# Layer 3's blocks of the last batch, taken as two halves of its tokens

**Profiler page.** How to read it: one execution, slowest core, us unless ns; L and a number is a source line. 1 busy time by engine, 2 the same in 40 slices (tenths; PEclk the granted TensorE clock), 3 DMA queues, 4 the chain that set the end, 5 groups by cost and what they waited for, 6 DMA issues and landing times.

```text
span 1404.4 us, 25943 instructions
## 1 busy us (share of the span) xinstructions
PE 1225.0 (87%) x9046; PEld 850.3 (61%) x9135; DVE 924.0 (66%) x2497; ACT 828.9 (59%) x1554; POOL 542.3 (39%) x1073
## 2 busy tenths in 40 slices
PE   5988999998999989898998987798888888788887
PEld 3666667776777757665676654465555545545554
DVE  2666766665554549766576789867859596776531
ACT  4656555554555436544565645568677776767761
POOL 4222253655333365655443271123423321323232
PEclk7999999999999999998999999999999999999998
DMA  5655422225665342312766552201312111111000
GB/s 165 190 174 177 151 76 61 61 78 149 184 179 159 115 127 77 120 31 70 208 192 187 161 167 72 82 14 46 84 46 83 34 44 38 53 54 46 8 9 15
DMA packets 98207, 140.01 MB, mean 100 GB/s; under 512 B 12320, under 2 KB 79520, under 8 KB 98080
## 3 DMA queue, kind: packets, MB, share of 16 engines
q1 hardware_dynamic: 90048, 105.58, 25.2%
q0 software_dynamic: 8032, 32.78, 8.1%
HBM read 65.43 MB, written 22.54 MB: 63 GB/s over the span
## 4 chain that ended last, share of the span: by engine, by line
PE 41%; DVE 22%; ACT 15%; POOL 12%; issue 7%; DMA 2%; another core or an unknown queue 0%; SPq 0%; ACTq 0%; DVEq 0%; POOLq 0%
PE ps L908 11%; DVE neg_max L1528 4%; PE ps L1128 4%; PE ps L1031 3%; PE ps L900 3%; DVE bn L1412 3%; PE ps L950 3%; PE ps L929 3%; ACT q_st L1320 2%; PE ps L916 2%; ACT probs L1308 2%; ACT xn L1265 2%; PE ps L893 2%; POOL rstd L1814 2%; PE ps L1092 2%
## 5 line engine op out<-in xcount | busy, mean ns | idle before, releaser
L1308 ACT ACTIVATE probs<-ps 128x384 f32<-128x384 f32 (+1 forms) x512 | 274.5, 542 | 198.3 <-PE ps L953 70.6
L1528 DVE TENSOR_REDUCE neg_max<-ps 128x2 f32<-128x512 f32 x256 | 173.4, 681 | 123.2 <-PE ps L929 67.3
L1811 POOL TENSOR_SCALAR var_eps<-mv 128x2 f32<-128x2 f32 x112 | 26.6, 237 | 486.7 <-DVE mv L1415 484.6
L929 PE MATMUL ps<-k_st,q_st 96*128 96x256 bf16 (+1 forms) x1024 | 186.1, 263 | 26.8 <-DMA q_st<-parts 12.1
L1525 DVE TENSOR_REDUCE tri<-ps 128x3 f32<-128x384 f32 x256 | 139.8, 550 | 104.4 <-PE ps L932 103.3
L950 PE MATMUL ps<-q_st,k_st 104*128 104x256 bf16 (+1 forms) x1024 | 186.0, 263 | 7.3 <-ACT q_st L1320 4.3
L1320 ACT ACTIVATE q_st<-ps 8x1024 bf16<-8x1024 f32 x128 | 130.2, 1017 | 20.0 <-PE ps L1012 17.0
L1031 PE MATMUL ps<-probs,v 128*32 128x256 f32 (+1 forms) x2048 | 126.6, 365 | 10.8 <-ACT probs L1308 10.3
L929 PEld LDWEIGHTS ps<-k_st,q_st 96*128 96x128 bf16 x1024 | 99.1, 99 | 59.4 <-issue 16.6
L893 PE MATMUL ps<-diag_s,ident_b 128*128 128x512 bf16 x433 | 111.8, 397 | 22.2 <-DVE ring L1739 6.5
L950 PEld LDWEIGHTS ps<-q_st,k_st 104*128 104x128 bf16 x1024 | 93.0, 100 | 59.2 <-issue 19.5
(11 more groups left out here) (255 smaller groups left out, 2673.3 us busy)
## 6 DMA issues: line engine op xcount, KB each, us to landing
k_st<-parts SPq DMA_DIRECT2D x192, 128.0 KB
q_st<-parts SPq DMA_DIRECT2D x192, 128.0 KB
x_rows<-wo SPq DMA_DIRECT2D x10, 768.0 KB, 5.9
ctx_t<-in_ctx_t SPq DMA_DIRECT2D x16, 256.0 KB, 3.3
ring<-x_rows SPq DMA_DIRECT2D x31, 128.0 KB
y_rows<-ring SPq DMA_DIRECT2D x31, 128.0 KB, 2.7
xn_t<-x_rows SPq DMA_DIRECT2D x31, 128.0 KB
y_rows<-vec SPq DMA_DIRECT2D x31, 128.0 KB, 3.2
```

The lines of the kernel that those rows point to most:

```text
L929: last = mm(t[:, c0:c0 + n], head(q_st, r, h, KROWS, j * P, P), head(k_st, r, h, KROWS, 0, n), start=j == 0 or L == 3, stop=L == 3, skip_g ...
L1308: nc.scalar.activation(probs[:, (hg % 2) * HPG + h4, 0:width], tile_of(key)[:, 0:width], ACT.Exp, scale=SCALE).then_inc(*tile_drained(key))
L1528: V.tensor_reduce(neg_max[:, hg, h4, :], tile_of(key).rearrange("p (j t) -> p j t", j=SJ), AX.X, ALU.max, negate=True).then_inc(*tile_drai ...
```

**Starting point.**

| | us |
|---|---|
| median of 3 runs | 1407.6 |
| lowest and highest run | 1404.91, 1412.63 |
| the profiled execution's own time | 1406.12 |
| span of its trace | 1404.4 |
| TensorE busy in the span | 1225.0 (87%) |
| VectorE, ScalarE, GpSimd busy | 924.0, 828.9, 542.3 |
| mean granted clock | 0.971 of full speed |

**Task.**

```python
def _L3_ffn_ref(x, qweights, scales, biases, lora_a, lora_b, ln_gamma, ln_beta):
    ...
    h = x
    for blk in range(3):
        i0, i1 = (2 * blk, 2 * blk + 1)
        y = _qlora_linear(h, qweights[i0], scales[i0], biases[i0], lora_a[i0], lora_b[i0])
        y = _layernorm(y, ln_gamma[blk], ln_beta[blk])
        y = jax.nn.gelu(y, approximate=False)
        y = _qlora_linear(y, qweights[i1], scales[i1], biases[i1], lora_a[i1], lora_b[i1])
        h = y + h
    return h
...
x = x + _L3_ffn_ref(_layernorm(x, axis=-1), L3_ffn_qweights, L3_ffn_scales, ...)
```

**Change tried.** The three blocks of the last batch leave `after_second` and go to a lane of their own for each half of its 256 tokens, `last_half(part, a)`, with steps of 128 tokens. The second half's lane is planned 1.0 us behind the first's, and a block is planned at 11.0 us instead of 23.8. The operations are the same on half the tokens, each half with its own PSUM tile, its own signals, its own four small GpSimd operations and its own store. The fillers ahead of the last batch's transposes change from 3, 18 and 18 to 2 for each half and block. In the diff, "..." marks lines left out.

```diff
@@ -124,12 +124,14 @@
...
-    "block_turn": {(0, 3): 3, (0, 4): 4, (1, 4): 5, (1, 5): 6, (1, 6): 9, (0, 7): 3, (2, 6): 8, (1, 7): 18,
-        (2, 7): 18},
+    "block_turn": {(0, 3): 3, (0, 4): 4, (1, 4): 5, (1, 5): 6, (1, 6): 9, (2, 6): 8},
+    "half_turn": {(0, 0): 2, (0, 1): 2, (1, 0): 2, (1, 1): 2, (2, 0): 2, (2, 1): 2},
+    "half_out": {},
+    "half_h_turn": {},
@@ -530,6 +532,8 @@
 
     t = START[3, b] + TIME[1] + 7.2
     yield from norm(part, "l3f", b, t)
+    if b == B - 1:
+        return
     for n in range(NBLK):
         s = t + NORM[1] + 23.8 * n
         yield s
@@ -554,6 +558,34 @@
     part.store(b)
 
 
+def last_half(part, a):
+
+    t = START[3, B - 1] + TIME[1] + 7.2 + NORM[1] + 1.0 * a
+    for n in range(NBLK):
+        s = t + 11.0 * n
+        yield s
+        part.half_in(n, a)
+        yield s + 1.4
+        part.half_bias(n, a)
+        yield s + 4.2
+        part.half_apply(n, a)
+        yield s + 5.2
+        part.half_turn(n, a)
+        yield s + 5.8
+        part.half_gelu(n, a)
+        yield s + 7.0
+        part.half_out(n, a)
+        yield s + 8.2
+        part.half_add(n, a)
+        if n < NBLK - 1:
+            yield s + 9.2
+            part.half_h_turn(n + 1, a)
+            yield s + 9.8
+            part.half_h_turned(n + 1, a)
+    yield s + 8.4
+    part.half_store(a)
+
+
 def values_load(part, b):
     yield max(START[3, b] - 2.5 * TIME[1], START[3, b - 3] + TIME[1] + 96.0 if 2 < b < 6 else 0.0)
     part.ctx_load(b)
@@ -563,7 +595,7 @@
...
-    lanes += [merge(part, b) for b in range(B)]
+    lanes += [merge(part, b) for b in range(B)] + [last_half(part, a) for a in range(SJ)]
@@ -745,6 +777,11 @@
+
+        LAST = B - 1
+
+        def half(a):
+            return slice(a * P, (a + 1) * P)
@@ -1209,6 +1247,39 @@
                 def block_out(n, b):
                     wait_drained(pe, ("yt", n, b))
                     token_out(("z", n, b), w3[:, 2 * n + 1, :, :], y_set(b)[1])
+
+                def half_product(t, key, act_t, weight, a):
+                    for kt in range(KT):
+                        last = mm(t[:, 0:D], act_t[:, kt, half(a)], weight[:, kt, :], start=kt == 0, stop=kt == KT - 1)
+                    last.then_inc(*tile_filled(key))
+
+                def half_turned(t, key, tok):
+                    for kt in range(KT):
+                        last = nc.tensor.transpose(t[:, kt * P:(kt + 1) * P], tok[:, kt * P:(kt + 1) * P], ident[:, :])
+                    last.then_inc(*tile_filled(key))
+
+                def half_in(n, a):
+                    t = claim(pe, ("y", n, LAST, a))
+                    wait_drained(pe, ("h", n, LAST, a) if n else ("xt", "l3f", LAST))
+                    Part.half_product(t, ("y", n, LAST, a), h_t(LAST), w3[:, 2 * n, :, :], a)
+
+                def half_turn(n, a):
+                    t = claim(pe, ("yt", n, LAST, a))
+                    idle(t, "half_turn", (n, a))
+                    pe.wait_ge(*ln_done.at((("y", n), LAST, a)))
+                    Part.half_turned(t, ("yt", n, LAST, a), y_set(LAST)[0][:, a, :])
+
+                def half_out(n, a):
+                    t = claim(pe, ("z", n, LAST, a))
+                    idle(t, "half_out", (n, a))
+                    wait_drained(pe, ("yt", n, LAST, a))
+                    Part.half_product(t, ("z", n, LAST, a), y_set(LAST)[1], w3[:, 2 * n + 1, :, :], a)
+
+                def half_h_turn(n, a):
+                    t = claim(pe, ("h", n, LAST, a))
+                    idle(t, "half_h_turn", (n, a))
+                    wait_drained(pe, ("z", n - 1, LAST, a))
+                    Part.half_turned(t, ("h", n, LAST, a), h_of(LAST)[:, a, :])
 
 
             program(Part, clock)
@@ -1267,6 +1338,9 @@
 
             normed_order = {n: [] for n in range(3)}
 
+            def half_tile(key):
+                return tile_of(key)[:, 0:KT * P].rearrange("p (k t) -> p k t", t=P)
+
             class Part(Idle):
                 def k_hi(L, b):
                     split_hi("k", L, b)
@@ -1388,6 +1462,25 @@
 
                 def h_turned(n, b):
                     drain(("h", n, b), h_t(b))
+
+                def half_apply(n, a):
+                    act.wait_ge(*ln_shift.at((("y", n, a), LAST)))
+                    y, T = y_set(LAST)[0][:, a, :], LAST * SJ + a
+                    nc.scalar.activation(y, y, ACT.Identity, scale=rstd[:, 0, T:T + 1], bias=shift[:, 0, T:T + 1]).then_inc(
+                        *ln_done.step((("y", n), LAST, a)))
+
+                def half_gelu(n, a):
+                    key = ("yt", n, LAST, a)
+                    wait_filled(act, key)
+                    for kt in range(KT):
+                        done = nc.scalar.activation(y_set(LAST)[1][:, kt, half(a)], half_tile(key)[:, kt, :], ACT.Gelu,
+                                                    scale=col[:, C_G + n, kt:kt + 1], bias=col[:, C_BETA + n, kt:kt + 1])
+                    done.then_inc(*tile_drained(key))
+
+                def half_h_turned(n, a):
+                    key = ("h", n, LAST, a)
+                    wait_filled(act, key)
+                    nc.scalar.activation(h_t(LAST)[:, :, half(a)], half_tile(key), ACT.Copy).then_inc(*tile_drained(key))
 
                 def block_gelu(n, b):
                     wait_filled(act, ("yt", n, b))
@@ -1778,6 +1871,24 @@
                         dve.wait_ge(*x_bias.at(("out", b)))
                     add(("z", n, b), b, x[:, mine(b), :] if n == NBLK - 1 else h_of(b), h_of(b))
 
+                def half_bias(n, a):
+                    key, y, T = ("y", n, LAST, a), y_set(LAST)[0][:, a, :], LAST * SJ + a
+                    wait_filled(dve, key)
+                    V.tensor_tensor(y, tile_of(key)[:, 0:D], vec[:, V_L3B + 2 * n, :], ALU.add).then_inc(*tile_drained(key))
+                    wait_drained(dve, key)
+                    V.bn_stats(bn[:, 0, T, :], y).then_inc(*ln_stats.step((("y", n), LAST, a)))
+                    dve.wait_ge(*ln_stats.at((("y", n), LAST, a)))
+                    V.bn_aggr(mv[:, 0, T, :], bn[:, 0, T, :]).then_inc(*ln_moments.step((("y", n), LAST, a)))
+
+                def half_add(n, a):
+                    key = ("z", n, LAST, a)
+                    dve.wait_ge(*x_bias.at(("f3", n, LAST, a)))
+                    if n == NBLK - 1:
+                        dve.wait_ge(*x_bias.at(("out", LAST, a)))
+                    wait_filled(dve, key)
+                    out = x[:, LAST * SJ + a, :] if n == NBLK - 1 else h_of(LAST)[:, a, :]
+                    V.tensor_tensor(out, tile_of(key)[:, 0:D], h_of(LAST)[:, a, :], ALU.add).then_inc(*tile_drained(key))
+
                 def sign():
                     dve.wait_ge(*load["w3"].at(0))
                     s = w[:, W_L0F, :, :].rearrange("p k n -> p (k n)")
@@ -1805,13 +1916,19 @@
             clear("half", neg_half[:, :], -0.5)
             pool.wait_ge(*const_ready.at("half"))
 
-            def power(p, b, eps):
+            def power(p, b, eps, a=None):
+
                 kind, tiles = kind_of(p), mine(b)
-                pool.wait_ge(*ln_moments.at((p, b, SJ - 1)))
+                if a is None:
+                    pool.wait_ge(*ln_moments.at((p, b, SJ - 1)))
+                else:
+                    tiles = slice(b * SJ + a, b * SJ + a + 1)
+                    pool.wait_ge(*ln_moments.at((p, b, a)))
+                    p = (*p, a)
                 G.tensor_scalar(var_eps[:, kind, tiles], mv[:, kind, tiles, 1], eps, None, ALU.add).then_inc(*ln_var.step((p, b)))
                 G.tensor_scalar(neg_mean[:, kind, tiles], mv[:, kind, tiles, 0], -1.0, None, ALU.mult).then_inc(*ln_mean.step((p, b)))
                 pool.wait_ge(*ln_var.at((p, b)))
-                G.tensor_tensor(rstd[:, kind, tiles], var_eps[:, kind, tiles], neg_half[:, :], ALU.pow).then_inc(*ln_rstd.step((p, b)))
+                G.tensor_tensor(rstd[:, kind, tiles], var_eps[:, kind, tiles], neg_half[:, 0:SJ if a is None else 1], ALU.pow).then_inc(*ln_rstd.step((p, b)))
                 pool.wait_ge(*ln_rstd.at((p, b)))
                 pool.wait_ge(*ln_mean.at((p, b)))
                 G.tensor_tensor(shift[:, kind, tiles], neg_mean[:, kind, tiles], rstd[:, kind, tiles], ALU.mult).then_inc(
@@ -1993,6 +2110,17 @@
                 def block_bias(n, b):
                     power(("y", n), b, LN_EPS)
 
+                def half_bias(n, a):
+                    power(("y", n), LAST, LN_EPS, a)
+
+                def half_gelu(n, a):
+                    wait_drained(pool, ("h", n, LAST, a) if n else ("xt", "l3f", LAST))
+                    h = h_of(LAST)[:, a, :]
+                    G.tensor_tensor(h, h, vec[:, V_L3B + 2 * n + 1, :], ALU.add).then_inc(*x_bias.step(("f3", n, LAST, a)))
+                    if n == NBLK - 1:
+                        pool.wait_ge(*x_bias.at(("f3", n, LAST, a)))
+                        G.tensor_tensor(h, h, x[:, LAST * SJ + a, :], ALU.add).then_inc(*x_bias.step(("out", LAST, a)))
+
                 def block_gelu(n, b):
```

(21 more changed lines are left out.)

**Predicted.** The prediction took the last batch's dependent chain, 41.5 us for three blocks, as the bound. Some 12 us saved, less about 1.4 and 2 to 3, plus about 2, gave net 10 to 11 and 1397 us, range 1392 to 1403.

**Effect.** The kernel needs nearly the same time, 0.43% less.

The kernel after takes 1401.38 us (median of 18 runs, 1397.62 to 1406.93), the kernel before 1407.4 us (18 runs, 1402.93 to 1415.78). The ratio is 0.9957, 95% interval 0.9939 to 0.9974. That is 6.0 us less, with 3.7 to 8.6 inside the interval (ratio times 1407.4). The ratios in this document are taken over all runs of both kernels, and so can differ by up to 0.0014 from those of the two medians beside them.

The account below looks back on a forecast made before the run.

Parts of the forecast that it names:

- No engine is full; the time is one dependent chain: Last batch's three blocks: each engine waits for the one before, 41.5 us from first layer-3 product to final add.
- Each block saves 4.0 us by halving: Last batch's blocks: shorter products, normalisation, bias add and other steps save about 4.0 us per block, some 12 in all.
- GpSimd's power saves nothing, and the second half trails by about 1.4 us: GpSimd's small operations: the 712 ns power is mostly fixed; the second half follows the first, ending about 1.4 us later.
- Steps in fixed order ahead of a ready half cost 2 to 3 us: TensorE's order puts one half, or batch 6's last block, before a ready half: perhaps 2 to 3 us more.
- One block stood behind batch 6 before; some 2 us come back: Last batch's block 1 also stood behind batch 6's product before the change; about 2 us in the change's favour.
- The clock may hold or fall earlier: TensorE's clock at the end: smaller gaps may hold it at full, or an earlier fall takes back 4 to 6 us.
- the sum: Last batch's chain: some 12 us saved, set against trailing half and fixed order, plus batch 6's wait; net 10 to 11 us.
- the forecast 10 to 11: Net gain in us claimed for the last batch's chain after all costs and savings.
- The 1397 us forecast: Whole kernel's predicted time after the change, range 1392 to 1403 us.
- the 0.5% that was given the best chance: Whole kernel: faster by over 0.5% had chance 0.73, within 0.5% 0.22, slower by over 0.5% 0.05.
- The way to a slower kernel, half clock throughout: Last batch: half clock and batch 6's doubled products between halves grow the chain from 41.5 to 45 us, giving 1411 us.

**Why the prediction was right in its range and too high in its gain.**

The main cause of the 6.0 us gain is the halving: it shortens the dependent chain of the last batch, which nothing else covers. With whole 256-token steps and the change's order and filler count the kernel took 1410.58 us, ratio 1.0012 (0.9989 to 1.0036) to the kernel before; with halves and the old order it took 1401.99 us, ratio 0.9954 (0.9931 to 0.9976), the same as the full change within its interval (0.9957, 0.9939 to 0.9974). In the trace the end of the program, from the last batch's last layernorm on, fell from 47.4 to 38.7 us.

Point by point:

- *No engine is full; the time is one dependent chain.* Right. In the last 35 us before the change the page has TensorE busy for seven tenths, fillers included (not eight, as was read), GpSimd for two, ScalarE and VectorE for one (ScalarE and GpSimd were read as three). Shorter steps gained, and the order alone hardly did: with TensorE at full clock throughout, the last add would end some 41.7 us into that last stretch before, 40.3 with whole steps in the new order and 34.3 after the change. These are estimates from the lengths of products and transposes at either clock; by them the order and the missing fillers give about 1.4 us and the halving 6.0.
- *Each block saves 4.0 us by halving.* Right for a half that nothing holds up, too much for two halves together. At full clock the whole third block takes some 11.0 us (12.9 less the 1.9 us that its first product lost to the half clock). With the second half planned 1 us further behind, the third block's first half took 7.4 us, 3.6 less, and it had no copy and transposes for a next block, which would add some 0.5. With both halves and no step of batch 6 (the batch ahead of the last) in between, the block takes 9.0 us to the end of the second half: 2.0 saved. TensorE runs the halves one after the other: both second products together took 1.97 us there, as the whole one did before (1.99 us).
- *GpSimd's power saves nothing, and the second half trails by about 1.4 us.* Nearly, and right. The power went from 712 to 576 ns, but the block now has two, and with the three small operations around each the second half's normalisation ends some 1.4 to 1.6 us behind the first's. Planning the second half 1 us later did not help: the last add came 1.0 us later, although the clock stayed full.
- *Steps in fixed order ahead of a ready half cost 2 to 3 us.* This is the step that failed, by size: it is some 5 us, an estimate from the trace after the change. Batch 6 stands in the way three times. Its product in the first block puts the second half's transposes 1.1 us later than in an undisturbed block (6.7 us into the block instead of 5.7). Its GELU on ScalarE, ahead of the second half's in the second block, puts the second half's second product about 0.8 us later. Its last product, in front of the third block, takes 1.73 us; with that product planned behind the block's first one, the last transposes started 1.9 us earlier. Besides, in the first two blocks the first half's GELU stands some 0.8 us behind the second half's normalisation on ScalarE.
- *One block stood behind batch 6 before; some 2 us come back.* About right, but they were spent again. Before, the first block took 14.9 us, where the second at full clock takes 12.3 (13.8 less some 1.5), so batch 6 cost it 2.6. With halves in the old order the first block still took 13.7 us; in the new order it took 10.1, and batch 6's steps stood in the second block instead, which took 11.8 us, all of it at full clock.
- *The clock may hold or fall earlier.* It fell later. Before, a product of 2.99, a transpose group of 1.11 and a product of 3.78 us ran at 1.2 GHz, about 3.3 us more than at 2.4 GHz; after, a transpose pair and the last products, about 1.5 us more. So some 1.8 us of the 9.2 us that the last add gained are the clock's, and the sum had put this at nothing. The last batch has 12 fillers now instead of 39; with as few and whole steps some 3.8 us were lost to the half clock, so the fillers alone don't explain it. In two of the five kernels that ran halves in the new order it did not fall at all before the last add.
- *Missing: what ends the program.* Before, the store came last. After, GpSimd's closing drain (the DRAIN record behind its last operation) did: 2.92 us from the last add to the end instead of 2.45. With GpSimd's last adds put ahead of its last normalisation this fell to 2.17 us and the time from the last layernorm to the end to 37.9 us. So the half clock of the change's last products most likely cost the total nothing: the drain would have ended the span at the same time.

The trace has 9.2 us to the last add, less 0.5 at the end: 8.8 us against the forecast 10 to 11 (its own terms, 12 less 1.4 less 2 to 3 plus 2, make 9.6 to 10.6). That it came this close is partly luck: the order cost some 2 to 3 us more than forecast, and the clock, which was not in the sum, gave 1.8 back. The measured 6.0 us (3.7 to 8.6) is lower still. The profiles can't show why, as they are one execution each and the instructions ahead of the last layernorm are the same; whether the time ahead of it grew stays open. The 1397 us forecast was 4.4 us too fast, inside the range of 1392 to 1403; the gain of 0.43% lies under the 0.5% that was given the best chance. The way to a slower kernel, half clock throughout, did not occur.

**What to carry to other kernels.**

Where a program ends in one dependent chain, cutting its steps in two and running the halves one behind the other shortens the chain. But the last half counts: sum the chain for the half that ends last, with the engine that serves both halves charged twice, and with every step of other work that the fixed order puts in between. Then list what each engine still does at the very end, the closing drains too: work that is off the chain can become the last event once the chain is short. To price a change at the end of a long program, read the end by itself, from a common event, as the spans of single executions differ by more than such a change is worth.

**What the hardware showed that was not expected.**

- GpSimd's closing drain ends about 4.95 us after its last operation: at 1403.6 us with the last operation ending at 1398.67 before, at 1400.6 with 1395.63 after the change, at 1398.7 with 1393.73 when batch 6's product was moved. In the Trainium skill, "VectorE: DVE Perf Modes", section "The DRAIN you can't avoid", drains of the closing code are put at about 12 ns on all five engines. The traces here differ, and they decide: 5.1 to 6.2 us on GpSimd, in records that begin where the last operation begins.
- Halving a store saves little: from issue to landing the 256 KB store took 2.0 us, one of 128 KB 1.7 us. The Trainium skill, "DMA: Bandwidth & Descriptors", section "Anatomy of one DMA — SWDGE (gpsimd) path", states a fixed part of about 2.0 us plus bytes over 436e9 a second, for another kind of queue than this one; the 0.3 us between the two sizes agrees with its second term. Its first term does not fit here: 2.0 us for 256 KB leaves some 1.4 us for the fixed part, and the measurement decides.
- The same instructions at the end can meet either clock: with batch 6's last product moved, the last block's second products took 1.97 us (granted clock 1.00), and 3.51 us (0.57) when GpSimd's adds had moved besides, with the same TensorE order. In the second kernel TensorE had stood idle for 0.84 us ahead of the block's first transposes, in the first for 0.21.
